# The last 512 tokens of a routed expert layer computed by all 32 experts from SBUF, with the gates as weights

**Profile.** How to read it: one execution, slowest core, us unless ns; L and a number is a source line. 1 busy time by engine, 2 the same in 40 slices (tenths; PEclk the granted TensorE clock), 3 DMA queues, 4 the chain that set the end, 5 groups by cost and what they waited for, 6 DMA issues and landing times.

```text
span 203.8 us, 3679 instructions
## 1 busy us (share of the span) xinstructions
PE 119.9 (59%) x1067; PEld 98.2 (48%) x1067; DVE 119.0 (58%) x555; ACT 86.0 (42%) x197; POOL 127.1 (62%) x146
## 2 busy tenths in 40 slices
PE   0797898988989599778993159978920000000000
PEld 0465676666865478678992139967810000000000
DVE  0887999999999879836654034571399122222220
ACT  2366888788786545546653012554730000000000
POOL 5000007777777777777787678777775777777730
PEclk9999999999999889999998555999985555555555
DMA  6699999991111147999998487999888324231411
GB/s 174 173 309 302 292 395 390 355 300 56 51 55 53 53 131 205 282 315 276 323 284 246 139 217 210 310 338 336 255 233 220 104 51 103 53 103 51 103 39 51
DMA packets 58115, 40.44 MB, mean 198 GB/s; under 512 B 4304, under 2 KB 53744, under 8 KB 58096
## 3 DMA queue, kind: packets, MB, share of 16 engines
q1 hardware_dynamic: 36768, 23.08, 37.7%
q10 hardware_dynamic: 17232, 8.74, 14.6%
q0 software_dynamic: 4096, 8.40, 13.9%
HBM read 21.32 MB, written 18.87 MB: 197 GB/s over the span
## 4 chain that ended last, share of the span: by engine, by line
PE 32%; POOL 17%; DMA 14%; DVE 10%; issue 10%; ACT 7%; SPq 6%; ACTq 1%; POOLq 1%; DVEq 0%
POOL yg L428 14%; DMA xc<-xrows 5%; SPq L373 4%; PE pPT L902 4%; DMA yrows<-yc 3%; PE pV L902 3%; PE pN L902 3%; POOL xrows L417 3%; ACT yc L468 2%; DMA xrows<-xn,ridx 2%; DMA pack_a<-in_pack_a 2%; PE pCK L917 2%; PE pV L996 2%; PE pO L940 2%; DVE xres L778 2%
## 5 line engine op out<-in xcount | busy, mean ns | idle before, releaser
L417 POOL DMA_INDIRECT xrows<-xn,ridx x64 | 63.0, 984 | 45.9 <-DVE ridx L795 27.3
L428 POOL DMA_INDIRECT yg<-yrows,yidx x64 | 61.4, 959 | 22.0 <-issue 18.9
L840 DVE SCALAR_TENSOR_TENSOR xres<-yg,gate,xres 128x128 f32<-128x128 f32 x64 | 18.0, 347 | 32.0 <-DMA yg<-yrows,yidx 31.6
L687 DVE COPY xcT<-pXQ 128x512 f32<-128x512 f32 x9 | 6.2, 689 | 17.0 <-PE pXQ L861 15.9
L902 PE MATMUL pPT<-W_all,xcT 128*128 (+1 forms) x96 | 14.0, 293 | 1.8 <-ACT xcT L478 1.0
L655 DVE BATCH_NORM_STATS2 stats<-xres 128x6 f32<-128x128 f32 x64 | 13.9, 280 | 0.3
L506 ACT ACTIVATE xn<-xres,nmr,rstd 128x128 f32<-128x128 f32 x32 | 13.2, 482 | 2.1 <-DVE nmr L757 1.6
L902 PEld LDWEIGHTS pPT<-W_all,xcT 128*128 128x128 f32 x96 | 12.5, 204 | 2.6 <-issue 2.4
L902 PE MATMUL pV<-W_all,xcT 128*128 128x128 f32 (+1 forms) x88 | 11.9, 278 | 0.4 <-issue 0.3
L468 ACT ACTIVATE yc<-pPT 128x512 f32<-128x512 f32 x12 | 7.1, 592 | 11.3 <-PE pPT L902 9.7
L902 PEld LDWEIGHTS pV<-W_all,xcT 128*128 128x128 f32 x88 | 10.7, 192 | 0.8 <-issue 0.8
(11 more groups left out here) (145 smaller groups left out, 280.0 us busy)
## 6 DMA issues: line engine op xcount, KB each, us to landing
yrows<-yc ACTq DMA_DIRECT2D x32, 256.0 KB, 4.1
xrows<-zeros SPq DMA_DIRECT2D x2, 2048.0 KB, 17.1
xc<-xrows SPq DMA_DIRECT2D x16, 256.0 KB, 4.4
xc<-xrows SPq DMA_DIRECT2D x64, 64.0 KB
out<-xres SPq DMA_DIRECT2D x8, 256.0 KB, 2.2
xrows<-xn,ridx POOLq DMA_INDIRECT x64
yg<-yrows,yidx POOLq DMA_INDIRECT x64, 2.6
ctxT<-in_ctx_T SPq DMA_DIRECT2D x3, 256.0 KB, 4.5
```

Of the source, the lines that this page charges most:

```text
L417: pool.indirect_dma_start(xrows[q // GQ], bass.IndirectOffsetOnAxis(ap=ridx[:, t, k:k + 1], axis=0), xn[:, t, :], None).then_inc(scat[q // ...
L428: pool.indirect_dma_start(yg[:, t, k, :], None, yrows[g], bass.IndirectOffsetOnAxis(ap=yidx[:, t, k:k + 1], axis=0)).then_inc(yg_in[q][k], 16)
L687: dve.tensor_copy(xcT[n % 4][:, :], t_bank(n)[:, :]).then_inc(xcT_dve_done, 1)
L840: last = dve.scalar_tensor_tensor(xres[:, t, :], yg[:, t, k, :], gate[:, t, k:k + 1], xres[:, t, :], ALU.mult, ALU.add)
```

**Starting point.**

- median of 3 runs: 206.56 us (204.75 to 206.92)
- the profiled execution: 205.81 us, span of its trace 203.8 us
- TensorE busy: 119.9 us (59%)
- VectorE busy: 119.0 us (58%)
- ScalarE busy: 86.0 us (42%)
- GpSimd busy: 127.1 us (62%): 64 scatters and 64 gathers
- granted clock of TensorE, mean: 0.822 of full speed

**Reference program.**

```python
x = x + proj_b                       # what _L0_attn_ref gives for n == bs
x = x + xattn(layernorm(x), ctx, ...)
x = x + ffn(layernorm(x), router_w, expert_weights)

def ffn(x, router_w, expert_weights):
    rw = softmax(einsum('bsh,eh->bse', x, router_w))         # 4096 tokens, 32 experts
    vals, idx = top_k(rw, 2)
    w_masked = zeros_like(rw).at[arange(T)[:, None], idx].set(vals)
    return sum(x_flat * w_masked[:, e:e+1] @ expert_weights[e] for e in range(32))
```

**Modification.** The last quad (q7) is no longer routed. It has no scatters, ranks, pieces or gathers; the second group has three quads, and 14 pieces instead of 16. The normalised q7 is transposed once in SBUF. Behind the last piece TensorE multiplies it with all 32 experts, 4 products of 128x128x128 for each expert, into five PSUM banks in turn. Each expert's result is weighted by `w_last`, which is the gate where the token uses the expert and zero elsewhere, and added to `xres`: for even experts in one step on VectorE, for odd ones by a scaling on ScalarE and an add on VectorE. The gates are made in two parts, and the combining of the quads is interleaved with the experts' sums. The core of the diff:

```diff
+ROUTED = NQ - 1
+GROUP_TILES = [GT, (ROUTED - GQ) * TQ]
+LAST_PAIRS = 6
+ALL_PIECES = PIECES + E // LC + LAST_PAIRS
...
-            for q in range(NQ):
-                sp.wait_ge(res_done, q + 1)
+            for q in [*range(GQ), NQ - 1, *range(GQ, ROUTED)]:
+                if q < ROUTED:
+                    sp.wait_ge(res_done, q + 1)
+                else:
+                    sp.wait_ge(dense_done, E)
                 sp.dma_start(out_v[:, tiles(q), :], xres[:, tiles(q), :]).then_inc(res_out, 16)
...
-            for q in range(NQ):
+            for q in range(ROUTED):
                 if q % GQ == 0:
                     pool.wait_ge(pad_done[q // GQ], 16)
...
-            for q in range(NQ):
+            for q in range(ROUTED):
                 g = q // GQ
                 if q % GQ == 0:
                     pool.wait_ge(yidx_done, g + 1)
                     for s in range(RING):
-                        pool.wait_ge(y_out[s], 16 * (PIECES // RING) * (g + 1))
+                        pool.wait_ge(y_out[s], stores_of(s, group_pieces(g)[-1] + 1))
...
+            def scale_dense(e):
+                act.wait_ge(dense_ps, e + 1)
+                act.wait_ge(w_last_done, 1)
+                wait(act, dense_done, e - 3)
+                for j in range(TQ):
+                    last = act.activation(scaled_y[e // 2 % 2][:, j, :], dense_bank(e)[:, j * D:(j + 1) * D], ACT.Copy,
+                                          scale=w_last[:, j, e:e + 1])
+                last.then_inc(dense_scaled, 1)
...
+                if n == 7:
+                    act.wait_ge(lin_done, 1)
+                    act.activation(lexp[:, tiles(ROUTED), :], lexp[:, tiles(ROUTED), :], ACT.Exp).then_inc(lexp_done, 1)
+                if n == 14:
+                    act.wait_ge(xn_last_ps, 1)
+                    act.activation(xnT[:, :], pR[:, :], ACT.Copy).then_inc(xn_last_done, 1)
+            for e in range(1, E, 2):
+                scale_dense(e)
...
+            def dense(e):
+                dve.wait_ge(w_last_done, 1)
+                wait(dve, dense_done, e)
+                if e % 2 == 0:
+                    dve.wait_ge(dense_ps, e + 1)
+                    for j in range(TQ):
+                        xt = xres[:, ROUTED * TQ + j, :]
+                        last = dve.scalar_tensor_tensor(xt, dense_bank(e)[:, j * D:(j + 1) * D],
+                                                        w_last[:, j, e:e + 1], xt, ALU.mult, ALU.add)
+                else:
+                    dve.wait_ge(dense_scaled, e // 2 + 1)
+                    last = dve.tensor_tensor(xres[:, tiles(ROUTED), :], xres[:, tiles(ROUTED), :],
+                                             scaled_y[e // 2 % 2][:, :, :], ALU.add)
+                last.then_inc(dense_done, 1)
...
             chunk_ends(1)
+            gates(0, tiles(ROUTED))
             dve_copy(10)
             chunk_tables(1)
             dve_copy(12)
             table_to_sbuf(1)
+            gate_sums(0, tiles(ROUTED))
+            expert_weights_last()
             dve_copy(14)
             row_shifts(0)
-            row_shift_sums()
+            row_shift_sums(0)
             chunk_places(0)
...
+            combine(0)
             dve_copy(28)
...
+            combine(1)
+            for e in range(4):
+                dense(e)
+            combine(2)
+            for e in range(4, 14):
+                dense(e)
+            combine(3)
+            for e in range(14, E):
+                dense(e)
+            for q in range(GQ, ROUTED):
+                combine(q)
...
+            def dense_products(e):
+                if e == 0:
+                    pe.wait_ge(xn_last_done, 1)
+                wait_dense_read(pe, dense_reuse(e))
+                for j in range(TQ):
+                    last = pe.matmul(dense_bank(e)[:, j * D:(j + 1) * D], xnT[:, j * P:(j + 1) * P],
+                                     W_all[:, e * D:(e + 1) * D], start=True, stop=True)
+                last.then_inc(dense_ps, 1)
...
+                if n == 13:
+                    transposes_last()
...
-            for n in range(PIECES, 2 * PIECES):
-                if n + AHEAD < 2 * PIECES:
+            for n in range(PIECES, ALL_PIECES):
+                if n + AHEAD < ALL_PIECES:
                     chunks_T(n + AHEAD)
                 products(n)
+            for e in range(E):
+                dense_products(e)
```

More of the change, by code:

```diff
@@ L51 @@
 PIECES = NC // LC
+LAST_PAIRS = 6
+ALL_PIECES = PIECES + E // LC + LAST_PAIRS
+GROUP_FURTHER = [NF, LAST_PAIRS * LC]
 FRONT_PIECES = 4
@@ L54 @@
 assert MAX_FURTHER <= NF
+assert (GROUP_TILES[1] * P * TOPK - 1) // P <= LAST_PAIRS * LC
 X_LOADS = [range(1), range(1, 2), range(2, 3), range(3, 5), range(5, NQ)]
@@ L74, in decoder_layer @@
     xrows = [nc.dram_tensor(f"xrows{g}", [E * REGION, D], f32).ap() for g in range(NGRP)]
-    yrows = [nc.dram_tensor(f"yrows{g}", [NC * P, D], f32).ap() for g in range(NGRP)]
+    yrows = [nc.dram_tensor(f"yrows{g}", [(E + GROUP_FURTHER[g]) * P, D], f32).ap() for g in range(NGRP)]
     y_v = [y.rearrange("(c p) d -> p c d", p=P) for y in yrows]
@@ L201, in decoder_layer @@
         yg = sb("yg", [P, NT, TOPK, D])
+        w_last = sb("w_last", [P, TQ, E])
+        w_two = sb("w_two", [P, TOPK, TQ, E])
+        scaled_y = [sb(f"scaled_y{i}", [P, TQ, D]) for i in range(2)]
         pXQ = pb("pXQ", [P, 512])
@@ L265, in decoder_layer @@
         half_done, res_done = sem("half_done"), sem("res_done")
+        xn_last_ps, xn_last_done, w_two_done, w_last_done = (
+            sem("xn_last_ps"), sem("xn_last_done"), sem("w_two_done"), sem("w_last_done"))
+        dense_ps, dense_scaled, dense_done = sem("dense_ps"), sem("dense_scaled"), sem("dense_done")
         block = stack.enter_context(nc.Block())
@@ L295, in where, with loads_of, stores_of, group_pieces @@
             g, m = divmod(n, PIECES)
+            if g == 1 and m >= 2 * LAST_PAIRS:
+                return g, m - LAST_PAIRS, 0
             return g, m // 2, n % 2
+        def loads_of(n):
+            return sum(16 * (LC if where(m)[2] else 1) for m in range(n % (2 * RING), n + 1, 2 * RING))
+        def stores_of(s, upto):
+            return 16 * len(range(s, upto, RING))
+        def group_pieces(g):
+            return range(g * PIECES, min((g + 1) * PIECES, ALL_PIECES))
+        def group_tiles(g):
+            return range(g * GT, g * GT + GROUP_TILES[g])
+        def dense_bank(e):
+            return [pR, pXQ, pCK, pS, pO][e % 5]
+        def dense_reuse(e):
+            return e - 5
+        def wait_dense_read(eng, e):
+            if e >= 0 and e % 2 == 0:
+                eng.wait_ge(dense_done, e + 1)
+            elif e >= 0:
+                eng.wait_ge(dense_scaled, e // 2 + 1)
         def by_vector(n):
@@ L374, in _ @@
             for g in range(NGRP):
-                sp.wait_ge(scat[g], 16 * GT * TOPK)
+                sp.wait_ge(scat[g], 16 * GROUP_TILES[g] * TOPK)
                 load(g * PIECES)
                 sp.wait_ge(tab_done, g + 1)
-                for n in range(g * PIECES + 1, (g + 1) * PIECES):
+                for n in group_pieces(g)[1:]:
                     load(n)
-            for q in range(NQ):
-                sp.wait_ge(res_done, q + 1)
+            for q in [*range(GQ), NQ - 1, *range(GQ, ROUTED)]:
[3 more added lines that the diff above has]
+                    sp.wait_ge(dense_done, E)
                 sp.dma_start(out_v[:, tiles(q), :], xres[:, tiles(q), :]).then_inc(res_out, 16)
@@ L534, in _ @@
                     act.activation(logit[:, tiles(b), :], lg_ps, ACT.Copy).then_inc(logit_done, 1)
-            for n in range(5, 2 * PIECES):
-                if n + 2 < 2 * PIECES and n % 2 == 1 and (n + 2) // PIECES == n // PIECES:
+            def scale_dense(e):
[6 more added lines that the diff above has]
+                last.then_inc(dense_scaled, 1)
+            for n in range(5, ALL_PIECES):
+                if n + 2 < ALL_PIECES and n % 2 == 1 and (n + 2) // PIECES == n // PIECES:
                     act_copy(n + 2)
@@ L617, in row_shifts, with row_shift_sums @@
             def row_shifts(g):
[L619 to L624, removed]
+                gn = GROUP_TILES[g]
+                gt = slice(g * GT, g * GT + gn)
+                link(dve.tensor_tensor(pick_all[:, 0:gn * TOPK, :], hot[:, gt, :, :].rearrange("p t k e -> p (t k) e"),
+                                       shift[:, g, :].unsqueeze(1).to_broadcast([P, gn * TOPK, E]), ALU.mult))
+            def row_shift_sums(g):
+                gn = GROUP_TILES[g]
+                link(dve.tensor_reduce(rshift[:, 0:gn, :].rearrange("p t k -> p (t k)"), pick_all[:, 0:gn * TOPK, :],
+                                       AX.X, ALU.add))
             def table_to_sbuf(g):
@@ L630, in chunk_places @@
             def chunk_places(g):
[L632 to L635, removed]
-                                              ALU.mult, ALU.add))
```

(85 more changed lines are left out.)

5 lines of the change are left out of this document (3 added, 2 removed).

**Predicted.** GpSimd's queue of gathers was taken to bound the kernel: 206.56 - 10 (8 gathers) - 1.7 (gap closed) + 1 (q7's added work) = 195.9 us. It predicted 195.8 us, between 192.8 and 201.0.

**Outcome.** New time over old: 0.9665, so faster.

The changed kernel took 199.47 us in the median of 4 runs (198.56 to 203.0), against 206.74 us of the kernel before on the same chip: a ratio of 0.9665, 95% interval 0.9565 to 0.9764. The profiled execution took 199.76 us, with a span of 197.9 us (before 205.81 and 203.8). Every kernel here also has executions that are some per cent longer than its fastest, and the ratios compare the fast ones alone.

The account below looks back on a forecast made before the run.

Parts of the forecast that it names:

- 8 gathers fewer: GpSimd's queue: removing 8 gathers at 1.25 us each gives 10 us.
- The gap between the groups' gathers: GpSimd between the two groups' gathers: second group's stores land before the first group's gathers end, closing 1.7 us.
- Its landing, two sums and one output store make the remaining 9.05 us: Kernel's end: after the last gather starts at 194.75 us, these were said to fill the remaining 9.05 us.
- The first gather was said to come at most 1 us later: Start of the gathers: q7's gates, weights and transpose ahead of the first group's indices and last store cost 1 us.
- The scatters end earlier, and that moves nothing at the start of the gathers: GpSimd: scatters end some 10 us earlier, but the first gather still waits for the first group's last store.
- The gathers were said to run at 1.25 us each: GpSimd from 113.39 us on: nothing but gathers, one each 1.25 us, interrupted only by a wait for second-group stores.
- Some 3 us to spare: VectorE between about 132 and 183 us: 48 us of sums and combining hide under the gathers, some 3 us left.
- a pair of experts: VectorE: an even expert's sums 1.15 us, an odd one's add about 0.7, with waits 2.0 us a pair, 32 in all.
- The second group's last stores were to land near 134 us: Second group: with 14 pieces instead of 16, stores land near 134 us, before the first group's gathers end.
- their removal start the second group at once: Second group's pieces: removing 8 scatters lets them follow the first group's at once.
- The rival, a clock that stays low through the experts' products: TensorE: pauses during combining drop the clock, last 23 experts end at 188 us, time about 205; within 1% given 0.04.
- The prediction thought a pause cheap: TensorE: a pause of 5 us before 144.56 left the clock full, so short pauses were expected to cost little.

**Why the prediction was right, and where it missed.**

The prediction forecast 195.8 us, between 192.8 and 201.0, with the gain made by 8 fewer gathers; measured were 199.47 us against 206.74. Direction and main cause held. The start of the gathers, the interval between them and the stretch behind the last one were all mis-sized, and what stands at the kernel's end was read wrongly. Below, the logits of q7 (when they are copied out) are the common point from which executions are compared, and a gather is one of GpSimd's indirect DMAs that fetch the expert rows.

**The main cause: 8 gathers fewer.** It said that from its first gather on GpSimd's queue bounds the kernel, and that 8 gathers at 1.25 us give 10 us. Shown: the stretch from the first gather to the last fell from 81.36 to 70.49 us. With 8 unused gathers put back into the changed kernel, it was 81.72 us, and the kernel took 207.25 us, span 205.0 instead of 197.9. The gap between the groups' gathers, put at 1.7 us, did close.

**"Its landing, two sums and one output store make the remaining 9.05 us" was misread, and the stretch grew.** The whole result had been stored at 200.8 us before the change and at 194.4 us after it. What ends last is GpSimd's DRAIN, the closing instruction of its queue (duration in ns as minimum, median and maximum, then first and last start in us; before, then after):

```profile
L79 POOLq DRAIN  x1: 22873/22873/22873, 180.7 to 180.7; - x1
```

```profile
L79 SPq DRAIN  x1: 13/13/13, 200.8 to 200.8; - x1
```

```profile
L85 POOLq DRAIN  x1: 25095/25095/25095, 172.6 to 172.6; - x1
```

```profile
L85 SPq DRAIN  x1: 13/13/13, 194.4 to 194.4; - x1
L85 SPq EVENT_SEMAPHORE  x1: 17/17/17, 197.9 to 197.9; - x1
```

It ended at 203.6 us before, 7.9 us behind the end of the last gather's instruction, and at 197.7 us after, 9.2 us behind it. So the stretch behind the last gather's start grew from 9.05 to 10.43 us. Over eight traces the 9.2 us came back each time that GpSimd made 112 indirect DMAs (five executions, four kernels), the 7.9 with 128, and 7.3 with 120 (two kernels). What the DRAIN waits for, and why its length does not simply follow that number, stays open. The device time is 1.8 to 2.3 us more than this span in every one of the traces, whichever engine ends it. That the DRAIN and not VectorE sets the end is borne out by a run without the experts' products and sums: VectorE waited 34.9 us for gathers, and from q7's logits to the end the kernel was only 1.1 us shorter, with the DRAIN again 9.2 us behind the last gather's instruction.

**The first gather was said to come at most 1 us later; it came 3.6 us later.** This term was mis-sized. 1.9 us lie ahead of q7's logits, and those are no cost of the change: over eight traces, whose kernels do the same work up to there, that point moved between 88.5 and 93.5 us, and between 90.7 and 93.5 in two executions of the changed kernel. 0.5 us is the added work (logits to the last store's issue 21.07, now 21.60 us). 1.2 us is the store itself: its issue to the first gather grew from 3.49 to 4.67 us.

**"The scatters end earlier, and that moves nothing at the start of the gathers" was wrong.** The second group's loads now start at 106.8 us instead of 113.6, beside the first group's last stores. The stores landed in 4.1 us, before in 2.5. With eight scatters kept, which holds those loads until 113.1 us, they landed in 2.5 us again and the first gather came 24.90 us behind q7's logits instead of 26.27, with all of q7's gate work in place. A run that held the loads only until the last piece was copied out let load and store go out within 0.04 us and won nothing back (26.25 us), so the sharing was not taken away by itself. But all eight traces fall in line: in the two where the loads start behind the last store, the first gather came 3.30 and 3.49 us behind that store's issue, and in the six where they run beside it, 4.44 to 5.22 us. The transfers of that stretch, before (108.6 to 112.3 us) and after (110.4 to 115.8 us), by queue: packets, MB, share of the 16 DMA engines; q10 has the stores, q1 the loads:

```profile
q10 hardware_dynamic: 1584, 0.79, 77.5%
```

```profile
q10 hardware_dynamic: 1805, 0.89, 55.9%
q1 hardware_dynamic: 1730, 0.82, 53.1%
```

The stores got 56% of the engines instead of 78%, while a packet of theirs took no longer: worked out from these rows, share times 16 engines times the stretch over the packets, 27 ns against 29. The Trainium skill, "DMA: Bandwidth & Descriptors", section "Latency and other measured facts", says that a DMA's fixed cost grows with the load on the memory; the landing times agree in direction, but with packets no longer than before, the rows speak for shared engines, and the fixed cost was not measured by itself.

**The gathers were said to run at 1.25 us each; 55 intervals took 1.7 us more than that.** Without the experts' sums they took 69.05 us for 68.75, with them 70.49. The changed kernel's timeline shows where (start, duration):

```profile
176.41 0.69 DVE L774 TENSOR_TENSOR xres<-xres,scaled_y 128x512 f32<-128x512 f32 x1
176.72 1.20 POOL L472 DMA_INDIRECT yg<-yrows,yidx  x1 [0.30 <-issue]
...
178.22 0.94 POOL L472 DMA_INDIRECT yg<-yrows,yidx  x1 [0.30 <-issue]
178.41 0.69 DVE L774 TENSOR_TENSOR xres<-xres,scaled_y 128x512 f32<-128x512 f32 x1
...
180.41 0.69 DVE L774 TENSOR_TENSOR xres<-xres,scaled_y 128x512 f32<-128x512 f32 x1
180.72 1.20 POOL L472 DMA_INDIRECT yg<-yrows,yidx  x1 [0.30 <-issue]
```

(L774 is the odd experts' add, L472 a gather.) A gather that starts well inside VectorE's 0.69 us add of two SBUF tensors ends 0.82 us behind the add: 176.41 + 0.69 + 0.82 = 177.92 = 176.72 + 1.20. Seven gathers of the changed kernel did, and took 1.04 to 1.31 us instead of 0.94, 1.62 us more in all, close to the 1.44 us that the run without the experts' sums won. Over all traces it is 41 of the 43 gathers that started inside such an add, each with 0.81 to 0.83 us from the add's end to its own; the two others had started within 0.04 us of the add's start and took 0.94 and 0.95. The 84 gathers that started inside an even expert's sum, whose one tensor lies in PSUM, all took 0.94 or 0.95 us (one at 175.47 us in this trace). The Trainium skill, "GPSIMD Engine Reference", section "1. Specifications", says that GpSimd shares its SBUF interface with VectorE and contends with its instructions that have two SBUF inputs; the traces agree with that. The combining's sums have two SBUF inputs as well, but last only 0.35 us, and gathers beside them took 1.08 us at most (the last one 1.00). No run took the odd experts' add away by itself.

**"Some 3 us to spare" for VectorE ahead of the last gather was mis-sized.** The sizes held: a pair of experts took 1.98 us (nine pairs from 167.20 to 185.01 us) for a forecast 2.0. The start did not. The second group's last stores were to land near 134 us, and the last was only issued at 146.97; the first expert's sum came at 147.73 us. TensorE had waited 4.6 us for VectorE to copy the transposes of piece 28, a copy that stands in VectorE's queue behind the gates' exponentials (8.64 us of waiting) and the first combining. With that copy moved ahead, the last store was issued 6.05 us and the experts' products began 6.8 us sooner, counted from q7's logits; the rest of the 13 us was not taken apart, but TensorE also waited 5.3 us for the second group's loads. VectorE then ran without waiting for a gather to the end and came free just as the last gather landed: nothing to spare in this execution, and 2.2 us in a second one of the same kernel.

That cost no time. The last gather's landing itself took 3.36 us behind its start instead of 2.46, and with the copy moved ahead 2.56; one more store of the result was issued at 189.71 us beside it, which no run took away. And the last sum is not what the kernel ends with: the result was stored 3.3 us ahead of the DRAIN's end. That is slack which the prediction did not count, as it took the sums and the store for the end.

**The scatters matter for that slack.** The prediction had their removal start the second group at once; that is right and needed. With eight of them kept in the changed kernel, the experts' products began 8.3 us later as counted from q7's logits, the last sums 10.1 us behind the last gather, and the result was stored at 200.0 us, 5.2 us behind the DRAIN's end at 194.8. From q7's logits to the end the kernel before took 114.97 us, the changed one 107.19, the changed one with eight scatters kept 111.65, and with eight gathers kept 116.53. So fewer gathers alone gave 3.3 us, fewer scatters alone lost 1.6, and the 7.8 us need both. Each is one execution, and two of the changed kernel differ by 1.7 us.

**The rival, a clock that stays low through the experts' products, did not come.** The granted clock was 0.66 from 140 to 150 us, behind a pause of 4.6 us, and 1.00 from 150 to 180, with TensorE 79% to 100% busy. So the clock did fall with a pause, but it rose again under the products that followed. The prediction thought a pause cheap because TensorE, before the change, was at the full clock behind a pause of 5 us that ended at 144.56 us. There was none: the 5 us are a load in the chain, and TensorE, busy with other pieces, had been idle for 0.23 us:

```profile
144.56 0.66 PE L861 MATMUL pO<-ident,xc 128*128 128x128 f32 x4 [0.23 <-DMA xc<-xrows]
```

After the change the products of the two pieces behind the 4.6 us pause (starts at 142.52 and 144.39 us, the experts' first at 146.09) took 1.87 and 1.70 us of TensorE, where those of a piece ahead of it took 0.89: 1.8 us for the low clock, which the slack at the end took up. The windows of the changed kernel (us, busy time of TensorE, weight loads, VectorE, ScalarE, GpSimd; granted clock, where 0.5 is 1.2 GHz and 1.00 is 2.4 GHz; DMA share, GB/s):

```profile
140.00:150.00 10.00, 7.48 (x47) 7.48 (x48) 5.84 (x21) 2.34 (x6) 7.56 (x9) 0.66 0.72 190
150.00:160.00 10.00, 8.56 (x74) 8.18 (x73) 9.00 (x28) 5.11 (x19) 7.81 (x8) 1.00 0.29 80
...
170.00:180.00 10.00, 10.00 (x82) 9.31 (x82) 9.10 (x27) 5.70 (x21) 7.56 (x9) 1.00 0.17 50
```

The profiled spans add up: 1.88 (ahead of the logits) + 0.53 (added work) + 1.18 (store to first gather) - 10.87 (gathers and the gap) + 1.38 (last gather's start to the end, where the DRAIN sets it) = -5.9 us, that is 203.8 to 197.9. The prediction had -10 - 1.7 + 1 = -10.7. Leaving out the variation ahead of the logits, the change was worth 7.8 us in these two traces, near the 7.3 us of the medians. The start of the gathers, the gathers themselves and the stretch behind them were all off to the same side, by 4.8 us together in these spans; it took the width of the range to hold the result.

**What to carry to other kernels.**

Where a queue of fixed-cost transfers sets the end, work moved off it can buy time even if it is much more arithmetic: 32 experts for every token of one quad cost VectorE 25 us more busy time in all and the kernel about 1.4 us, through the gathers that they lengthened. Before counting on it, follow the replacement work from its first input through every in-order queue: its total was forecast well here, but it began at 139.5 us and not at 132, and the experts' part only at 147.7, in part because of one copy behind an unrelated wait. Look at what ends the span, down to each engine's closing instruction, before you call an engine's last sum the end: here an engine that was through with its last transfer's instruction still held the program for 7 to 9 us. And a transfer that becomes free to start earlier will run beside something; look for which landing the critical engine waits at that moment.

**What the runs showed of the hardware beyond that.**

- The same program reached the same point (q7's logits) at 90.7 and 93.5 us, and eight programs alike up to there at 88.5 to 93.5 us. In those from 92.6 us on, the granted clock from 70 to 80 us was 0.52 to 0.56, in the others 0.83 to 0.85. Effects of 1 us cannot be read from the totals of this kernel, only from stretches counted from a common point.
- GpSimd's DRAIN ended 7.3 to 9.2 us behind its last gather's instruction, and the same length, 9.2 us, came back in five executions with 112 indirect DMAs. A printed chain that ends in the sums does not show it: from the start of the last four sums to the end of the span it took between 3.7 and 7.9 us, although the sums and the 256 KB store behind them (landed in 2.2 us each time) were the same.
